# Packing of the row maxima moved from SyncE to ScalarE in a four-layer cross-attention kernel

## Chip, cores and metric

The kernel runs on one core of one Trainium2 chip. The metric is the device time of one execution in microseconds (us). Times of single runs of the kernel before are 1409.0 to 1412.35 us.

## What is computed

The input `x` is 8 batches of 112 query rows of 320 numbers, the context 8 batches of 375 tokens of 512 numbers. Four cross-attention layers follow one another, each with 20 heads of 16, an output projection, a bias and the residual. The first layer splits the context into four parts, each with key and value weights and a softmax of its own:

```python
q = _heads(hidden_states @ to_q_w)
h_txt = _sdpa(q, _heads(ehs_txt @ to_k_w), _heads(ehs_txt @ to_v_w))      # 77 tokens
h_obj = _sdpa(q, _heads(ehs_obj @ to_k_object_w), _heads(ehs_obj @ to_v_object_w))   # 4
h_oth = _sdpa(q, _heads(ehs_oth @ to_k_others_w), _heads(ehs_oth @ to_v_others_w))   # 4
h_ip = _sdpa(q, _heads(ehs_ip @ to_k_ip_w), _heads(ehs_ip @ to_v_ip_w))   # 290
out = (_merge(h_txt) + _merge(h_obj) + _merge(h_oth) + _merge(h_ip)) @ to_out_w + to_out_b + residual
```

The second has 367 text tokens and 8 others under a mask that is made from boxes, the third 77 and 298 tokens, the fourth 371 text tokens and 4 others, whose scores take a term from the normalised mean context under each row's probabilities (here the norms of those 4 tokens are needed).

## The kernel before, in words

The work is 32 units, u = 8 x layer + batch. Layers 0 and 2 have two long segments in a score row (77 tokens and the rest), layers 1 and 3 one. The groups of 4 tokens ("small") are treated apart.

A unit's front on TensorE (PE): the key and value projections of the context into two PSUM banks ("kv" pieces: K 0 to 2, then V), the query projection Q (L896) into the bank `misc`, 20 score matmuls, one for each head (L910). K and Q are split into three bf16 parts: ScalarE (ACT) makes the first and second, VectorE (DVE) the remainder and the third of Q, GpSimd (POOL) the third of K. SyncE (SP) packs these parts by DMA into `k_packed` and `q_packed`: for K 6 transfers of 16 heads (L690) and 12 of the last 4 heads (L693, L694), for Q 12 (L705, L706). DVE takes the row maxima of each score matmul (L1358), one for each segment, into `neg_max`.

Then the maxima become extra rows of `q_packed`, so that the back scores come out with the maximum already taken off. PE transposes `neg_max` (L916), ACT copies the first bf16 part into `max_parts` (`maxima` of ACT, by L1075), DVE makes the remainder (L1365), and SP's `pack_m` (L712) writes 4 rows of `q_packed`, one DMA of 1x20x112 for each segment and part:

```python
def pack_m(u, part):
    sp.wait_ge([m1_ready, m2_ready][part], u + 1)
    for s in range(2):
        row, first = PROWS + 2 * s + part, H * min(s, len(SEGS[layer(u)]) - 1)
        sp.dma_start(QP[u % 3][row:row + 1, :, :], MP[first:first + H, part, :]).then_inc(m_packed, 16)
```

A unit's back: 15 groups of transposed scores (`back_scores`, L942; the first waits for `m_packed` of all four DMAs), exponentials on ACT (L1163), probabilities times values (L968, L971), the sums of heads (H, L1012), the division on DVE, a transposition together with the small tokens' part (T, L1022 and L1025) and the output projection (R, L1036). In layers 0, 1 and 3 the small scores go another way: DVE and ACT make small probabilities, PE transposes them ("t", L922).

Once at the start, and twice later, `setup` projects the small tokens' keys and values (X, L768; Xt, L778) through `misc`; SP stores the values to DRAM ("small", L676) and ACT loads them back repeated (`load_small_v`, "l", L1196, which waits for that store for each layer's first unit). "mask" is the chain on DVE that makes layer 1's mask (L1271 to L1280); "N" is the norms of layer 3's small tokens (PE L784, DVE L1300 on, ACT square root L1106). ACT also issues each context load ("L", L1080, 750 KB), two units ahead.

The order on each engine comes from `make_plan`: each step has an engine, a cost in us, a place in time, the steps that it comes after, and a lag until others may see it. A list scheduler (`Plan.run`) takes, whenever an engine is free, the ready step with the earliest place. A kind's steps stay in order among themselves. PE, ACT, DVE, POOL and SP then run their lists in that order; waits are by semaphores. So a cost or lag that is changed in the plan moves instructions on all engines.

Of the kernel before, what the change touches and what calls it, by code (L numbers as in the profile page):

```python
# [8 lines left out]
ALU = mybir.AluOpType  # L9
# [55 lines left out]
def batch(u):  # L65
    return u % B
# [97 lines left out]
class Plan:  # L164
# [8 lines left out]
    def __init__(self):  # L173
        self.steps, self.next, self.chain = {}, {}, {}
        self.takes, self.leaves, self.begin = {}, {}, {}

    def add(self, engine, kind, u, n, us, place, after, chain=None, lag=0.15):
# [7 lines left out]
        self.steps[key] = (engine, us, lag, place, after)  # L185
        return key

    def run(self):
# [6 lines left out]
        free = {e: 0.0 for e in ("PE", "ACT", "DVE", "POOL", "SP")}  # L195
        ready = {e: [] for e in free}
# [13 lines left out]
        while any(ready.values()):  # L210
# [17 lines left out]
            free[e] = end  # L228
            order[e].append((end,) + key[1:])
# [13 lines left out]

LANDED = {"kip": 7.5, "k": 10.0, "q": 12.0, "v": 14.0, "vip": 16.5, "context": 19.0, "small": 30.0}


def make_plan():
# [15 lines left out]
    def follow(engine, kind, u, n, us, after, chain=None, lag=0.12, then=0.0):  # L263

        base = max([place.get(a[1:], 0.0) if a[0] == "PE" else plan.steps[a][3] for a in after if a] + [0.0])
        return add(engine, kind, u, n, us, base + then, after, chain, lag)
# [12 lines left out]
    def unit_front(u):  # L279

        l = layer(u)
        if u < 2:
            context = None
        else:
            p = len(PIECES[layer(u - 2)]) - 1
            context = add("ACT", "L", u, 0, 0.5, slots[u - 2], [("PE", "kv", u - 2, (p, parts_of(u - 2, p) - 1))], lag=5.0)
        weights = past("SP", "W", l) if batch(u) == 0 else None
        packs = []
        for p, (kind, i) in enumerate(PIECES[l]):
# [15 lines left out]
            if kind == "K":  # L305
# [27 lines left out]
        for r, part in enumerate(QORDER):  # L333
            packed = follow("SP", "q", u, r, 0.9, [(one, two, three)[part], free], lag=3.2)
# [5 lines left out]
        m = pe("M", u, 0, 0.12, [top, past("SP", "M2", u - 1)])  # L340
        plan.takes[m] = "misc"
        one = follow("ACT", "M", u, 0, 0.3, [m, past("SP", "M2", u - 1)])
# [27 lines left out]
    def unit_back(u):  # L370
# [6 lines left out]
        if small_groups(u):  # L377
            loaded = add("ACT", "l", u, 0, 0.45 * small_groups(u), slots[u + 1] + 8.0,
                         [past_small("POOL", "w", u), past("SP", "small", [0, 1, 1, 2][l]) if batch(u) == 0 else None], lag=3.0)
# [58 lines left out]
    def setup(i):  # L438
# [8 lines left out]
        follow("SP", "small", i, 0, 0.5, [copied], lag=3.0)  # L447
# [8 lines left out]
    for u in range(UNITS):  # L456
        if u == 1:
            follow("DVE", "mask", 0, 0, 2.5, [("PE", "Xt", 0, 0)], then=60.0)
# [4 lines left out]
        if u == 7:  # L463
            norms = pe("N", 0, 0, 0.25, [("DVE", "mask", 0, 0)])
# [39 lines left out]
def build(nc, ins, out_t):  # L504
    dram_vs = nc.dram_tensor("small_v", (5, B, 4, C), F32, kind="Internal").ap()
    with ExitStack() as ctx:
# [40 lines left out]
        MX = sb("neg_max", [SQ, 4 * H])  # L547
# [90 lines left out]
        def _(sp):  # L638
# [69 lines left out]
            def pack_m(u, part):  # L708
                sp.wait_ge([m1_ready, m2_ready][part], u + 1)
                for s in range(2):  # L710
                    row, first = PROWS + 2 * s + part, H * min(s, len(SEGS[layer(u)]) - 1)
                    sp.dma_start(QP[u % 3][row:row + 1, :, :], MP[first:first + H, part, :]).then_inc(m_packed, 16)  # L712

            for _, kind, u, n in SYNC:
# [4 lines left out]
                elif kind in ("M1", "M2"):  # L719
                    pack_m(u, int(kind[1]) - 1)  # L720
# [35 lines left out]
        def _(pe):  # L756
# [169 lines left out]
            def back_scores(u, k):  # L926
                g, c = k // NT, k % NT
                if k == 0:
# [4 lines left out]
                    pe.wait_ge(m_packed, 64 * (u + 1))  # L933
# [139 lines left out]
        def _(act):  # L1073
# [92 lines left out]
            def maxima(u):  # L1166
                ns = len(SEGS[layer(u)])
                act.wait_ge(m_ready, u + 1)
                if u:
                    act.wait_ge(m_packed, 64 * u)  # L1170
                copy(MP[0:ns * H, 0, :], MI[0:ns * H, 0:SQ]).then_inc(m1_ready, 1)
# [34 lines left out]
            for _, kind, u, n in SCALAR:  # L1206
# [38 lines left out]
        def _(dve):  # L1245
# [95 lines left out]
            def max_of(u, h):  # L1341
# [365 lines left out]
```

## Time and profile before

| | |
|---|---|
| median of 3 runs | 1409.71 us (1409.0 to 1412.35) |
| the profiled execution | 1408.63 us |
| its span in the profile | 1406.8 us |
| mean granted clock of TensorE | 0.971 |
| PE, DVE, ACT, POOL busy | 94%, 54%, 33%, 16% of the span |
| DMA | 146855 packets, 110.74 MB |

The span is the time between the first and the last instruction on the engines; 1.8 us lie around it. In the rows further below a time is in us from the span's start; "L712" is line 712 of the kernel; out<-in are tiles; what stands in brackets at a row's end is the idle time just before the instruction and what ended it. "PEclk" is the granted clock as a share of full speed.

### The profile page before, as it was taken

The numbers are of one execution on the slowest core, as the hardware profiler recorded it, in microseconds if no ns is written. First come the engines' busy times: TensorE is split into PE (matmuls) and PEld (weight loads), VectorE is DVE, ScalarE is ACT, GpSimd is POOL, SyncE is SP. The second block draws the span as 40 slices with busy tenths as digits, with TensorE's granted clock in tenths as the row PEclk, the third lists the DMA queues.
The fourth block names the chain that finished last, engine by engine and source line by source line (L and its number), as shares of the span: only waits on it lengthen the run. The fifth ranks groups of instructions, "written<-read, shape, count | busy, mean of one in ns | idle before, by whom it ended". The sixth has DMA issues, their size and how long they took to land.

```text
span 1406.8 us, 31383 instructions
## 1 busy us (share of the span) xinstructions
PE 1317.6 (94%) x12323; PEld 949.2 (67%) x12323; DVE 755.9 (54%) x2585; ACT 459.0 (33%) x991; POOL 222.3 (16%) x387
## 2 busy tenths in 40 slices
PE   6499899999999999899999999999999999999985
PEld 5277787777777777677777776776656666665553
DVE  1265566566666666454555554555555555556533
ACT  1133333334344443333333333331313213132221
POOL 1111011111211111110000000012221222222221
PEclk9699999999999999999999999999999999999997
DMA  9777255569566656544555556451404324040000
GB/s 277 144 132 136 46 84 89 83 107 152 95 103 94 92 88 106 105 74 83 76 77 77 77 78 88 70 80 37 64 24 61 52 33 70 15 62 2 8 6 5
DMA packets 146855, 110.74 MB, mean 79 GB/s; under 512 B 88512, under 2 KB 146708, under 8 KB 146708
## 3 DMA queue, kind: packets, MB, share of 16 engines
q1 hardware_dynamic: 120580, 77.76, 39.0%
q10 hardware_dynamic: 26128, 30.97, 7.8%
q8 instruction: 98, 1.61, 0.6%
q14 instruction: 49, 0.40, 0.1%
HBM read 46.71 MB, written 1.35 MB: 34 GB/s over the span
## 4 chain that ended last, share of the span: by engine, by line
PE 76%; SPq 15%; DMA 4%; issue 2%; ACT 1%; DVE 1%; POOL 1%; POOLq 0%; DVEq 0%; ACTq 0%
PE kv L987 13%; PE kv L872 10%; PE scores L910 7%; PE kv L856 7%; PE scores_t L942 7%; PE o_acc L971 6%; PE misc L1036 5%; PE misc L896 4%; SPq L693 4%; SPq L694 4%; PE kv L848 3%; PE kv L878 3%; DMA q_packed<-max_parts 2%; SPq L712 2%; PE kv L866 2%
## 5 line engine op out<-in xcount | busy, mean ns | idle before, releaser
L1358 DVE TENSOR_REDUCE neg_max<-scores 112x1 f32<-112x77 f32 (+2 forms) x960 | 357.3, 405 | 62.0 <-PE scores L910 61.6
L1163 ACT ACTIVATE probs<-scores_t 128x448 f32<-128x448 f32 (+3 forms) x480 | 248.0, 543 | 421.0 <-PE scores_t L942 351.7
L942 PEld LDWEIGHTS scores_t<-q_packed,k_packed 100*128 100x128 bf16 (+3 forms) x1920 | 148.1, 112 | 94.1 <-DMA q_packed<-max_parts 28.9
L942 PE MATMUL scores_t<-q_packed,k_packed 100*128 100x112 bf16 (+3 forms) x1920 | 172.5, 216 | 36.3 <-DMA q_packed<-max_parts 26.1
L910 PE MATMUL scores<-k_packed,q_packed 96*112 96x375 bf16 x640 | 201.7, 333 | 1.5 <-DVE neg_max L1358 0.9
L987 PE MATMUL kv<-probs,gram 128*128 128x448 f32 (+1 forms) x480 | 199.5, 551 | 0.0
L1581 POOL TENSOR_TENSOR k_parts<-k_rest,k_parts 128x367 bf16<-128x367 f32 (+3 forms) x96 | 71.1, 741 | 513.6 <-ACT k_parts L1075 482.5
L1356 DVE COPY small_scores<-scores 112x8 f32<-112x8 f32 (+1 forms) x480 | 76.3, 159 | 136.5 <-PE scores L910 133.9
L987 PEld LDWEIGHTS kv<-probs,gram 128*128 128x128 f32 (+1 forms) x480 | 84.8, 186 | 76.6 <-issue 71.5
L1428 DVE TENSOR_TENSOR gp<-kv,probs 128x448 f32<-128x448 f32 (+1 forms) x120 | 75.0, 625 | 105.3 <-PE kv L987 105.2
L1618 POOL TENSOR_TENSOR gp<-gp 128x448 f32<-128x448 f32 x80 | 90.4, 1130 | 255.0 <-DVE gp L1428 255.0
L971 PE MATMUL o_acc<-probs,v 128*22 128x112 f32 (+3 forms) x3840 | 124.2, 262 | 0.0
L872 PE MATMUL kv<-wb_v,ctx 128*128 128x320 f32 (+2 forms) x384 | 122.4, 441 | 0.0
L872 PE MATMUL kv<-wa_vip,ctx 128*128 128x320 f32 (+2 forms) x384 | 120.1, 438 | 0.0
L910 PEld LDWEIGHTS scores<-k_packed,q_packed 96*112 96x112 bf16 x640 | 81.0, 130 | 51.8 <-issue 28.8
L971 PEld LDWEIGHTS o_acc<-probs,v 128*22 128x22 f32 (+3 forms) x3840 | 91.2, 102 | 23.7 <-issue 21.4
L856 PE MATMUL kv<-ctx,wb_k 128*128 128x367 f32 (+1 forms) x256 | 90.1, 477 | 0.0
L1075 ACT ACTIVATE k_parts<-kv 128x367 bf16<-128x367 f32 (+3 forms) x96 | 41.1, 428 | 138.7 <-PE kv L856 68.4
L856 PE MATMUL kv<-ctx,wa_kip 128*128 128x290 f32 (+1 forms) x256 | 75.9, 430 | 7.8 <-DMA ctx<-in_ctx 7.8
L1036 PEld LDWEIGHTS misc<-o_t,wo 128*128 128x128 f32 x576 | 75.8, 208 | 6.4 <-issue 1.7
L872 PEld LDWEIGHTS kv<-wa_vip,ctx 128*128 128x128 f32 (+2 forms) x384 | 67.2, 187 | 18.7 <-issue 0.7
L872 PEld LDWEIGHTS kv<-wb_v,ctx 128*128 128x128 f32 (+2 forms) x384 | 65.9, 186 | 18.1 <-issue 1.3
(131 smaller groups left out, 1543.0 us busy)
## 6 DMA issues: line engine op xcount, KB each, us to landing
k_packed<-k_parts SPq DMA_DIRECT2D x192, 187.5 KB, 7.0
ctx<-in_ctx ACTq DMA_DIRECT2D x32, 750.0 KB, 5.0
q_packed<-q_parts SPq DMA_DIRECT2D x192, 56.0 KB, 5.7
k_packed<-k_parts SPq DMA_DIRECT2D x192, 23.5 KB, 3.8
k_packed<-k_parts SPq DMA_DIRECT2D x192, 23.4 KB, 3.7
small_v_rep<-small_v ACTq DMA_DIRECT2D x40, 100.0 KB
q_packed<-q_parts SPq DMA_DIRECT2D x192, 14.0 KB, 5.3
q_packed<-max_parts SPq DMA_DIRECT2D x128, 4.4 KB
```

Source lines behind the costliest of these rows:

```text
L856: last = mm(dst[:, t0:t1], w[:, k, c0:c0 + 128], ct[:, k, t0:t1], start=(k == 0), stop=(k == NCK - 1))
L872: last = mm(dst[0:r, 0:C], ct[:, k, 128 * i:128 * i + r], w[:, k, :], start=(k == 0), stop=(k == NCK - 1))
L910: mm(SB_[n % 2][0:SQ, 0:T], QP[u % 3][0:PROWS, h, :], KP[u % 3][0:PROWS, h, :], start=True, stop=True).then_inc(s_ready, 1)
L942: last = mm(ST[n % 2][0:r, j * SQ:(j + 1) * SQ], KP[u % 3][0:XROWS, h, 128 * c:128 * c + r], QP[u % 3][0:XROWS, h, :], start=True, stop=True)
L971: last = mm(OT[32 * j:32 * j + VW, o0:o0 + SQ], VA[u % 3][0:r, c, 4 * g + j, :], pt[0:r, c, j * SQ:(j + 1) * SQ], start=(c == 0), stop=(c ...
L987: m = mm(dst[0:r, 0:4 * SQ], GM[u % 3][j][0:rj, 128 * (i - j):128 * (i - j) + r], PT[gn % 2][0:rj, j, :], start=(j == 0), stop=(j == i))
L1036: last = mm(MI[:, t * SQ:(t + 1) * SQ], WO[l][:, k, c0:c0 + 128], OTF[:, k, :], start=(k == 0), stop=(k == NT - 1))
L1163: nc.scalar.activation(PT[gn % 2][0:r, c, :], ST[n % 2][0:r, 0:4 * SQ], ACT.Exp, scale=SCALE).then_inc(exp_done, 1)
L1356: v.tensor_copy(dst, src[0:SQ, MAIN[l]:MAIN[l] + 4 * m].rearrange("p (g n) -> p g n", g=m))
L1358: last = v.tensor_reduce(MX[:, s * H + h:s * H + h + 1], src[0:SQ, t0:t1], AX.X, ALU.max, negate=True)
L1428: v.tensor_tensor(ZT[gn % 2][0:r, i, :], KVB[BANK["g", u, k]][0:r, 0:4 * SQ], PT[gn % 2][0:r, i, :], ALU.mult).then_inc(z_ready, 1)
L1618: g_.tensor_tensor(zt[0:r, 0, :], zt[0:r, 0, :], zt[0:r, i, :], ALU.add) \
```

## The change

SP's `pack_m` goes; ACT gets one. It issues one DMA for each part, which writes that part's rows of both segments at once (2x20x112 from 40 partitions), so `m_packed` counts 32 for each unit and not 64. In layers with one segment DVE copies the 20 maxima once more, so that 40 rows are always there. Before its first transfer ACT waits until the back scores of unit u - 3, which read the same buffer of `q_packed`, are done.

The planner no longer gives a DMA a fixed lag: `moves` is the time that the transfer takes on its engine's queue, the queue's time is added up from `LOADED` on, and a step lands 1.8 us after the queue is through. The mask comes after unit 0's last row maximum, the norms after unit 6's Q.

```diff
+            if key in self.moves:
+                queue[e] = max(queue[e], end) + self.moves[key]
+                lag = queue[e] + 1.8 - end
...
+LOADED = {"SP": 29.0, "ACT": 16.0}
...
-            context = add("ACT", "L", u, 0, 0.5, slots[u - 2], [("PE", "kv", u - 2, (p, parts_of(u - 2, p) - 1))], lag=5.0)
+            context = add("ACT", "L", u, 0, 0.5, slots[u - 2], [("PE", "kv", u - 2, (p, parts_of(u - 2, p) - 1))],
+                          moves=3.2)
...
-                                        [three, past("PE", "b", u - 3, CHUNKS - 1)], lag=6.5 if i == 1 else 4.0)
+                                        [three, past("PE", "b", u - 3, CHUNKS - 1)], moves=1.1 if i == 1 else 0.6)
...
-            packed = follow("SP", "q", u, r, 0.9, [(one, two, three)[part], free], lag=3.2)
+            packed = follow("SP", "q", u, r, 0.9, [(one, two, three)[part], free], moves=0.5)
...
-        follow("SP", "M1", u, 0, 0.9, [one], lag=2.0)
-        follow("SP", "M2", u, 0, 0.9, [two], lag=2.0)
+        follow("ACT", "M1", u, 0, 0.45, [one, free], lag=0.1, moves=0.1)
+        follow("ACT", "M2", u, 0, 0.45, [two], "M1", moves=0.1)
...
-            b = pe("b", u, k, 0.21, [("SP", "M2", u, 0), ring("b", u * CHUNKS + k - 2),
+            b = pe("b", u, k, 0.21, [("ACT", "M2", u, 0), ring("b", u * CHUNKS + k - 2),
...
-        follow("SP", "small", i, 0, 0.5, [copied], lag=3.0)
+        follow("SP", "small", i, 0, 0.5, [copied], moves=0.3)
...
-            follow("DVE", "mask", 0, 0, 2.5, [("PE", "Xt", 0, 0)], then=60.0)
+            follow("DVE", "mask", 0, 0, 2.5, [("DVE", "s", 0, H - 1)], then=1.0)
...
-            norms = pe("N", 0, 0, 0.25, [("DVE", "mask", 0, 0)])
+            norms = pe("N", 0, 0, 0.25, [("DVE", "mask", 0, 0), ("PE", "Q", 6, 0)])
...
-            def pack_m(u, part):
-                sp.wait_ge([m1_ready, m2_ready][part], u + 1)
-                for s in range(2):
-                    row, first = PROWS + 2 * s + part, H * min(s, len(SEGS[layer(u)]) - 1)
-                    sp.dma_start(QP[u % 3][row:row + 1, :, :], MP[first:first + H, part, :]).then_inc(m_packed, 16)
...
-                    pe.wait_ge(m_packed, 64 * (u + 1))
+                    pe.wait_ge(m_packed, 32 * (u + 1))
...
+                copy(MP[:, 0, :], MI[0:2 * H, 0:SQ]).then_inc(m1_ready, 1)
+
+            def pack_m(u, part):
+
+                if part == 0:
+
+                    if u > 2:
+                        act.wait_ge(st_ready, CHUNKS * (u - 2))
+                act.wait_ge([m1_ready, m2_ready][part], u + 1)
+                act.dma_start(QP[u % 3][PROWS + part:XROWS:2, :, :], MP[:, part, :]).then_inc(m_packed, 16)
...
+                if h == H - 1 and len(SEGS[l]) == 1:
+
+                    step(last)
+                    last = v.tensor_copy(MX[:, H:2 * H], MX[:, 0:H])
                 last.then_inc(s_used, 1)
```

In the order of instructions three places matter. The first is unit 10, in layer 1. On SP the four transfers of the maxima stood behind the twelve pieces of a unit's last K, of which the last two are shown (before):

```order
L693 DMA k_packed<-k_parts 16x4x188
L694 DMA k_packed<-k_parts 16x4x187
L712 DMA q_packed<-max_parts 1x20x112 x4
L690 DMA k_packed<-k_parts 16x8x750 x6
L705 DMA q_packed<-q_parts 16x8x224
L706 DMA q_packed<-q_parts 16x4x112
```

Now they stand on ACT, two to a unit, behind that unit's context load (L1081) and its own copy of the maxima:

```order
L1164 ACTIVATE probs<-scores_t 128x448
L1164 ACTIVATE probs<-scores_t 111x448
L1076 ACTIVATE v<-kv 111x20x16
L1081 DMA ctx<-in_ctx 128x4x375
L1076 ACTIVATE max_parts<-misc 40x112
L1185 ACTIVATE small_exp<-small_exp 112x160
L1180 DMA q_packed<-max_parts 2x20x112 x2
L1076 ACTIVATE k_parts<-kv 128x367
L1076 ACTIVATE k_parts<-k_rest 128x367
L1076 ACTIVATE o_t<-misc 128x336
```

SP's list has no such row any more. In units 16 to 22 the context load stands behind the two transfers, in units 2, 3, 6 and 7 copies of K or V stand between them, as here in unit 7:

```order
L1081 DMA ctx<-in_ctx 128x4x375
L1185 ACTIVATE small_exp<-small_exp 112x160
L1076 ACTIVATE max_parts<-misc 40x112
L1180 DMA q_packed<-max_parts 2x20x112
L1076 ACTIVATE k_parts<-kv 128x367 x2
L1180 DMA q_packed<-max_parts 2x20x112
L1076 ACTIVATE k_parts<-k_rest 128x367
L1076 ACTIVATE o_t<-misc 128x336
```

The second place is the beginning on PE. Before, the query projection of unit 1 (the second L896 here comes behind unit 0's last values, L872) came first, then the small tokens (L768), with the norms (L784) behind their transposition (L778):

```order
L872 MATMUL kv<-wa_vip,ctx 111x320 x4
L896 MATMUL misc<-xt,wq 128x112 x9
L768 MATMUL misc<-wb_k,gram 32x320
L768 MATMUL misc<-wb_v,gram 32x320
L768 MATMUL misc<-k_packed,gram 32x320 x2
```

So L768 stands behind that Q. At the end of the same piece on PE, before:

```order
L768 MATMUL misc<-wb_k,gram 32x320
L768 MATMUL misc<-wb_v,gram 32x320
L768 MATMUL misc<-k_packed,gram 32x320 x2
L778 MATMUL misc<-ident,gram 128x64 x3
L784 MATMUL misc<-gram,ones 112x128
L896 MATMUL misc<-xt,wq 128x112 x9
L768 MATMUL misc<-wb_k,gram 32x320 x2
```

Now L769 (the same operation) comes directly behind the values of unit 0, and no norms stand behind L779:

```order
L873 MATMUL kv<-wa_vip,ctx 128x320 x8
L873 MATMUL kv<-wa_vip,ctx 111x320 x4
L769 MATMUL misc<-wb_k,gram 32x320
L769 MATMUL misc<-wb_v,gram 32x320
L769 MATMUL misc<-k_packed,gram 32x320 x2
```

No Q stands between. The end of the same piece on PE is now:

```order
L769 MATMUL misc<-wb_k,gram 32x320
L769 MATMUL misc<-wb_v,gram 32x320
L769 MATMUL misc<-k_packed,gram 32x320 x2
L779 MATMUL misc<-ident,gram 128x64 x3
L897 MATMUL misc<-xt,wq 128x112 x9
L769 MATMUL misc<-wb_k,gram 32x320 x2
```

Unit 1's query projection (the L897 behind L779) has moved behind the small tokens, and the norms have gone to unit 6. On SP the pieces of unit 1's Q, which stood ahead of unit 0's K pieces, stand behind them, and the store of the small tokens' values stands behind two weight loads.

The third place is the end of unit 0 on DVE. Before, the small scores and the next unit's remainders followed the last maximum:

```order
L1358 TENSOR_REDUCE neg_max<-scores 112x1 x2
L1392 TENSOR_REDUCE small_max<-small_scores 112x40
L1393 TENSOR_TENSOR small_exp<-small_scores,small_max 112x160
L1312 TENSOR_TENSOR k_rest<-kv,k_parts 128x367
L1339 TENSOR_TENSOR q_parts<-q_rest,q_parts 128x336
L1401 TENSOR_REDUCE small_sum<-small_exp 112x40
L1402 RECIPROCAL small_rec<-small_sum 112x40
L1407 TENSOR_TENSOR small_probs<-small_exp,small_rec 112x160
L1365 TENSOR_TENSOR max_parts<-misc,max_parts 40x112
```

Now the mask (L1282 to L1291) stands there, ahead of the small probabilities (L1414 on) and of the remainder of the maxima (L1379):

```order
L1369 TENSOR_REDUCE neg_max<-scores 112x1 x2
L1405 TENSOR_REDUCE small_max<-small_scores 112x40
L1406 TENSOR_TENSOR small_exp<-small_scores,small_max 112x160
L1282 TENSOR_SCALAR inside<-boxes,grid 112x32 x4
L1284 TENSOR_TENSOR inside<-inside 112x32 x3
L1285 TENSOR_SCALAR ip_mask<-inside 112x8x4
L1286 TENSOR_REDUCE any_inside<-inside 112x8
L1287 TENSOR_SCALAR ip_mask<-any_inside 112x8x4
L1291 TENSOR_TENSOR gram<-gram 128x128
L1414 TENSOR_REDUCE small_sum<-small_exp 112x40
L1415 RECIPROCAL small_rec<-small_sum 112x40
L1420 TENSOR_TENSOR small_probs<-small_exp,small_rec 112x160
L1379 TENSOR_TENSOR max_parts<-misc,max_parts 40x112
```

What moved is the mask, from the beginning to between the last maximum and everything that unit 0's back needs.

## Rows read from the trace of the kernel before

**Rows 1.** The page: busy time of each engine, share of the span, instructions.
```profile
PE 1317.6 (94%) x12323; PEld 949.2 (67%) x12323; DVE 755.9 (54%) x2585; ACT 459.0 (33%) x991; POOL 222.3 (16%) x387
```

**Rows 2.** TensorE's waits: who waits, for what, us in all, times, longest.
```profile
PE scores_t L942 <- DMA q_packed<-max_parts: 26.1, 14, 5.7
```

**Rows 3.** Timeline of TensorE, 5 of the 14: start, us, instruction, idle before.
```profile
143.69 0.37 PE L942 MATMUL scores_t<-q_packed,k_packed 100*128 100x112 bf16 x4 [4.01 <-DMA q_packed<-max_parts]
...
440.64 0.37 PE L942 MATMUL scores_t<-q_packed,k_packed 100*128 100x112 bf16 x4 [1.26 <-DMA q_packed<-max_parts]
...
570.95 0.56 PE L942 MATMUL scores_t<-q_packed,k_packed 100*128 100x112 bf16 x4 [5.71 <-DMA q_packed<-max_parts]
...
754.36 0.37 PE L942 MATMUL scores_t<-q_packed,k_packed 100*128 100x112 bf16 x4 [1.41 <-DMA q_packed<-max_parts]
...
860.20 0.37 PE L942 MATMUL scores_t<-q_packed,k_packed 100*128 100x112 bf16 x4 [2.12 <-DMA q_packed<-max_parts]
```

**Rows 4.** Timeline of ScalarE, VectorE and SP in unit 19; chain of waits.
```profile
745.96 0.26 ACT L1075 ACTIVATE max_parts<-misc 40x112 bf16<-40x112 f32 x1 [1.82 <-PE misc L916]
...
746.25 0.27 DVE L1365 TENSOR_TENSOR max_parts<-misc,max_parts 40x112 bf16<-40x112 f32 x1
...
750.07 3.10 SPq L712 DMA_DIRECT2D q_packed<-max_parts  x4
...
752.46 1.85 DMA q_packed<-max_parts
```

**Rows 5.** Stretches: us, busy PE, PEld, DVE, ACT, POOL, granted clock, DMA share, GB/s.
```profile
144.00:148.00 4.00, 4.00 (x29) 3.96 (x28) 0.50 (x2) 0.67 (x2) 0.00 (x0) 0.57 0.43 89
...
860.50:864.50 4.00, 4.00 (x18) 3.07 (x15) 1.68 (x5) 1.54 (x3) 0.00 (x0) 0.60 0.00 0
```

**Rows 6.** Timeline of ScalarE in unit 10, and one stretch of it.
```profile
431.90 0.40 ACTq L1080 DMA_DIRECT2D ctx<-in_ctx  x1
...
432.82 0.25 ACT L1075 ACTIVATE max_parts<-misc 20x112 bf16<-20x112 f32 x1 [0.49 <-PE misc L916]
...
434.00:436.00 2.00, 2.00 (x13) 1.43 (x12) 1.32 (x5) 0.14 (x1) 0.00 (x0) 1.00 1.06 372
```

**Rows 7.** The page's SP queue; ACT issues of L1196 (ns min/median/max, first, last).
```profile
q1 hardware_dynamic: 120580, 77.76, 39.0%
...
L1196 ACTq DMA_DIRECT2D small_v_rep<-small_v x40: 743/773/1534, 52.5 to 1309.2; - x40
```

**Rows 8.** The beginning: timelines of TensorE, SP and ScalarE, chain of waits.
```profile
31.47 2.16 PE L896 MATMUL misc<-xt,wq 128*128 128x112 f32 x18
43.01 0.71 PE L768 MATMUL misc<-wb_k,gram 128*32 128x320 f32 x1 [9.38 <-DVE q_rest L1335]
...
72.26 0.34 PE L910 MATMUL scores<-k_packed,q_packed 96*112 96x375 bf16 x1 [0.53 <-DMA k_packed<-k_parts]
...
47.62 0.68 SPq L668 DMA_DIRECT2D k_packed<-segments  x1
...
52.51 2.35 ACTq L1196 DMA_DIRECT2D small_v_rep<-small_v  x2
...
63.90 0.45 ACT L1075 ACTIVATE q_parts<-misc 128x336 bf16<-128x336 f32 x1 [7.49 <-issue]
...
59.65 12.48 DMA k_packed<-k_parts
```

**Rows 9.** Mask and the end of unit 0: timelines of VectorE and TensorE.
```profile
50.18 2.10 DVE L1271 TENSOR_SCALAR inside<-boxes,grid 112x32 f32<-112x32 f32 x4
...
94.84 0.59 DVE L1358 TENSOR_REDUCE neg_max<-scores 112x1 f32<-112x77 f32 x2
...
54.34 0.77 PE L784 MATMUL misc<-gram,ones 128*112 128x128 f32 x2 [5.65 <-DVE gram L1280]
...
97.41 1.01 PE L862 MATMUL kv<-ctx,wa_k 128*128 128x77 f32 x8
```

**Rows 10.** Timeline of ScalarE: the norms' table load.
```profile
54.89 1.28 ACT L1106 ACT_TABLE_LOAD   x1 [6.89 <-issue]
```

More of the change, by code:

```diff
@@ L174, in __init__, with add @@
         self.steps, self.next, self.chain = {}, {}, {}
-        self.takes, self.leaves, self.begin = {}, {}, {}
-    def add(self, engine, kind, u, n, us, place, after, chain=None, lag=0.15):
+        self.takes, self.leaves, self.begin, self.moves = {}, {}, {}, {}
+    def add(self, engine, kind, u, n, us, place, after, chain=None, lag=0.15, moves=None):
         key = (engine, kind, u, n)
@@ L185, in add @@
         self.steps[key] = (engine, us, lag, place, after)
+        if moves is not None:
+            self.moves[key] = moves
         return key
@@ L195, in run @@
         free = {e: 0.0 for e in ("PE", "ACT", "DVE", "POOL", "SP")}
+        queue = dict(LOADED)
         ready = {e: [] for e in free}
@@ L261, in pe, with follow @@
                    "late" if kind in ("T", "R") else "values" if kind in ("n", "g") else None, lag)
-    def follow(engine, kind, u, n, us, after, chain=None, lag=0.12, then=0.0):
+    def follow(engine, kind, u, n, us, after, chain=None, lag=0.12, then=0.0, moves=None):
         base = max([place.get(a[1:], 0.0) if a[0] == "PE" else plan.steps[a][3] for a in after if a] + [0.0])
-        return add(engine, kind, u, n, us, base + then, after, chain, lag)
+        return add(engine, kind, u, n, us, base + then, after, chain, lag, moves)
     def past(engine, kind, u, n=0):
@@ L339, in unit_front @@
                                                        past("DVE", "h2", u - 3)] if h == 0 else []))
-        m = pe("M", u, 0, 0.12, [top, past("SP", "M2", u - 1)])
+        m = pe("M", u, 0, 0.12, [top, past("ACT", "M2", u - 1)])
         plan.takes[m] = "misc"
-        one = follow("ACT", "M", u, 0, 0.3, [m, past("SP", "M2", u - 1)])
+        one = follow("ACT", "M", u, 0, 0.3, [m, past("ACT", "M2", u - 1)])
         two = follow("DVE", "M", u, 0, 0.3, [one])
         plan.leaves[two] = m
-        follow("SP", "M1", u, 0, 0.9, [one], lag=2.0)
-        follow("SP", "M2", u, 0, 0.9, [two], lag=2.0)
+        follow("ACT", "M1", u, 0, 0.45, [one, free], lag=0.1, moves=0.1)
+        follow("ACT", "M2", u, 0, 0.45, [two], "M1", moves=0.1)
         if l < 2:
@@ L378, in unit_back @@
             loaded = add("ACT", "l", u, 0, 0.45 * small_groups(u), slots[u + 1] + 8.0,
-                         [past_small("POOL", "w", u), past("SP", "small", [0, 1, 1, 2][l]) if batch(u) == 0 else None], lag=3.0)
+                         [past_small("POOL", "w", u), past("SP", "small", [0, 1, 1, 2][l]) if batch(u) == 0 else None], moves=0.7)
             ready = follow("POOL", "w", u, 0, 0.9 * small_groups(u), [loaded, past_small("PE", "T", u)], then=6.0)
@@ L1166, in maxima @@
             def maxima(u):
-                ns = len(SEGS[layer(u)])
                 act.wait_ge(m_ready, u + 1)
                 if u:
-                    act.wait_ge(m_packed, 64 * u)
-                copy(MP[0:ns * H, 0, :], MI[0:ns * H, 0:SQ]).then_inc(m1_ready, 1)
+                    act.wait_ge(m_packed, 32 * u)
+                copy(MP[:, 0, :], MI[0:2 * H, 0:SQ]).then_inc(m1_ready, 1)
[5 more added lines that the diff above has]
+                act.dma_start(QP[u % 3][PROWS + part:XROWS:2, :, :], MP[:, part, :]).then_inc(m_packed, 16)
             def small_exp(u):
```

12 lines of the change are left out of this document (5 added, 7 removed).

## The prediction

> **What bounds the kernel now.** I read the page's busy times first, then TensorE's waits, its timeline, the chain of waits, and the granted clock in short stretches. TensorE (PE) is busy for 1317.6 of the span's 1406.8 us, no other engine over 54% [rows 1]. So the time is PE's work plus PE's waits, and a change off PE pays only where PE waits. Of those waits the largest group is the first back score of a unit (L942), which waits for the packed maxima: 26.1 us in 14 waits, the longest 5.7 [rows 2]. They lie from 143.69 (4.01 us) to 860.20 (2.12) [rows 3]; in layer 3 there are none.
>
> Unit 19 shows why one comes about [rows 4]. The maxima's first part is ready at 745.96 + 0.26 = 746.22, the second at 746.25 + 0.27 = 746.52. Their four transfers are issued on SP from 750.07 to 753.17 only, since SP takes its list in order and was issuing K pieces, and the last needs 1.85 us more to land. So of the 7.8 us from 746.52 to PE's 754.36, 3.5 are SP's queue and 3.1 four issues; PE stood for the last 1.41 only [rows 3].
>
> A long wait costs twice. After the one at 143.69 the granted clock averages 0.57 over 4 us, after the last 0.60 [rows 5]: part of the work runs at 1.2 GHz, not 2.4. That is 4 x 0.43 = 1.7 us and 4 x 0.40 = 1.6. Five waits of 1.85 us or more are followed by such a stretch, the shorter ones by none.
>
> **The change part by part.**
>
> *Maxima by ACT, two transfers for four.* ACT's own copies make the first part, and VectorE's 0.27 us the second, so ACT can issue right behind them. One ACT issue of a small transfer takes 0.77 us [rows 7]. In unit 19's case the second would be issued by about 747.8, and with 1.85 us to land be there at 749.7, 3.3 us ahead of 752.95 (754.36 less 1.41), where PE would have begun. In layer 1 it is closer: in unit 10 the maxima are copied at 432.82, the second issue would end near 434.9, and PE, unstalled, begins at 440.64 - 1.26 = 439.38 [rows 3, 6]: 4.5 us left for landing. I remove all 26.1 us, and the clock's 5 x 1.7 = 8.5 with it.
>
> *What stands in the new queue.* In units 8 to 14 the context load is issued on ACT just ahead (431.90), and it fills the DMA engines, at a share of 1.06 in 434 to 436 [rows 6]. A piece behind it lands late: between nothing and a wait as unit 10 has now (1.26). I take 0.4 for each of 7 units, 2.8, nearer nothing since 4.5 us are more than twice the 1.85. In units 2, 3, 6 and 7 copies of the next K or V (which wait for PE) stand between the two issues: between nothing and 1.26 again; I take 0.8 for each, 3.2. Together **+6.0**, ends 0 and 13.9.
>
> *ACT's extra issues.* Two of 0.77 us in each unit, 1.5 us on an engine that is busy for 33% [rows 1]. In layer 3 no wait pays for it: +0.5, ends 0 and 3. The extra copy of 20 columns on VectorE in layers 1 and 3 is below the 0.27 of [rows 4], 16 times, on the way to maxima that have 3.3 us or more of slack: nothing. Once that slack is gone it is 4.3. SP loses four issues of 3.1 us per unit [rows 4]; K and Q pieces go out earlier, but PE's scores wait for none of them after the beginning, so I count nothing.
>
> *The beginning.* Now PE runs the projection of unit 1's Q at 31.47 (ending 33.63), and L768, which needs the same bank misc, then waits 9.38 us until DVE has read it, to 43.01; SP's next loads wait for L768 (47.62), and behind them stand K's pieces, of which the one at 59.65 takes 12.48 us to land; the first scores start at 72.26 [rows 8]. The new order puts L768 ahead of that Q. It can start at 31.5 to 33.6, finishes its 4.6 us (43.01 to 47.62) by 36 to 38, and SP goes on about 9.4 us earlier; four pieces of unit 1's Q leave the stretch too, 0.77 us each, 3.1. The most is 12.5. Against it: the store of the small tokens' values now stands behind two weight loads on SP, and ACT's reload of them (52.51, 2.35 us) waits for the store, with the copy of the next Q (now unit 2's at 63.90, then unit 1's) behind it on ACT, and PE's second L768 behind that. Issued near 41, landing 12.48 later at the worst, it would let ACT go on at 55.8, 8.1 us earlier than now. I take the middle, **-10**. With one Q less ahead of it, a later Q comes to lie where PE is bound: 2.16 us [rows 8], **+2.2**.
>
> *The mask.* Its chain on VectorE begins at 50.18 and ends with L1280, for which PE waits until 54.34 [rows 9]: 4.1 us. It now stands between unit 0's last maximum (94.84 + 0.59 = 95.43) and the work on which unit 0's probabilities and maxima depend. PE has kv work to 98.42 [rows 9]; then it waits for the transposed small probabilities, and no other rows of unit 0 can go. I take 3.9 us of the 4.1 and the clock's 1.7 behind so long a wait, **+5.6**; ends 0 (other scores fill it) and 5.8.
>
> *The norms.* They leave the beginning (PE waited 5.65 us there, inside the stretch counted above) for unit 6, with a table load of 1.28 us on ACT [rows 10] and a second one to go back. ACT's 2.6 us are mostly covered by PE's queue: **+0.8**, ends 0 and 4.3 (2.6 and a clock's 1.7).
>
> **The sum.** -26.1 - 8.5 + 6.0 + 0.5 - 10 + 2.2 + 5.6 + 0.8 = -29.5. The profiled execution took 1408.63, so 1379.1. The median of the runs, 1409.71, is 1.08 above it: **1380**.
>
> **The rivals.**
>
> *A. The new piece itself is slow (slower).* It has 40 rows of 224 bytes. SP's queue spends 0.39 x 16 x 1406.8 / 120580 = 0.073 us on a packet [rows 7]; if all 40 go through one engine, one behind the other, a piece takes 2.9 us, and shared with SP's packets on the same engine 5.8. It decides where the second piece lands over 4.5 us after its issue in layer 1. Then units 8 to 14 wait 2.9 us and lose 1.7 to the clock, 7 x 4.6 = 32; units 2, 3, 6, 7 the same, 4 x 4.6 = 18; units 16 to 22 about 1 each, 7; less the 6.0 counted, +51: **1431**. For it: the context load in front. Against it: the profile's old pieces landed 1.85 us after issue in the middle of SP's traffic. The Trainium skill ("DMA: Bandwidth & Descriptors", section "Why a DMA increments its semaphore by 16 and not by 1") speaks against the change here: a transfer uses the largest number of engines up to 16 that divides the slowest dimension of both sides, so 10 for the old 1x20x112 from 20 partitions and 2 for the new 2x20x112 from 40. By an estimate from that, 20 packets stand on each of two engines, 1.5 us instead of 0.15; no row of the profile shows the number of engines. Chance 0.07.
>
> *B. The beginning is not gained.* The loads fill the DMA engines, and K's pieces land by bytes, not by when they were issued; the 12.48 us of [rows 8] speak for it, the idle 9.38 us before them against it. Then 1380 + 10 = **1390**. Chance 0.14.
>
> *C. The order of units 0 to 4 and 6 to 11 is worse on PE.* PE's list is written anew there, and two new waits like that at 143.69, 4.01 + 1.7 each, add 11.4: **1391**. Nothing in the profile shows them; the mask is the likeliest place. Chance 0.12.
>
> *D. The transfers are not what it says.* If the maxima land as late as now since ACT is held up as SP was, 26.1 + 8.5 stay and 6.0 + 0.5 aren't added: -10 + 2.2 + 5.6 + 0.8 = -1.4, **1408**. Against it: ACT is 33% busy. Chance 0.04.
>
> **How the numbers follow.** The forecast has 0.63. About 0.3% (4.2 us) is what a measurement tells from no change: below 1405.5 lie the forecast, B and C, 0.89; within it D, 0.04; above A, 0.07. The range goes from **1364** (1380, less 2.5 for the beginning, 5.6 for the mask, 6.0 for the waits and 1.3 for norms and layer 3 is 1364.6) up to **1398** (the upper ends of the waits, +7.9, and with them the norms' and layer 3's 6.0, or B or C with part of these); it leaves out A, D and the far parts of the rest.
>
> **What would show it.** Right: the wait of L942 for the packed maxima under 7 us, spread over layer 1; no half-clock stretch after units 16 to 22; first scores near 62; a hole in PE near 89 with VectorE in the mask's lines; PE busy about as now less 8. Wrong: the same wait at 3 us or more in units 8 to 14 (A); first scores after 69 (B); new waits of PE in units 0 to 11 for anything else (C); the maxima's transfers issued on ACT over 4 us after their copies (D).

## The result and the profile after

The changed kernel takes 1387.58 us (median of 4 runs, 1383.4 to 1388.11), the kernel before, timed beside it, 1411.03 (4 runs). The ratio is 0.9828, with a 95% interval of 0.9804 to 0.9853: 23.5 us faster. The profiled execution took 1387.93 us with a span of 1386.1; against the span of 1406.8 before, 20.7 us are gone, and the sums below are made against these two.

The page's line of busy times, and TensorE's waits: who waits, for what, us in all, times, longest. The kernel's lines have moved by one on TensorE (L942 is now L943).

```profile
PE 1312.1 (95%) x12323; PEld 945.0 (68%) x12323; DVE 755.3 (54%) x2601; ACT 456.7 (33%) x991; POOL 222.6 (16%) x387
...
PE scores_t L943 <- DMA q_packed<-max_parts: 8.7, 2, 4.9
...
PE scores L911 <- DMA q_packed<-q_parts: 4.3, 1, 4.3
...
PE misc L923 <- DVE max_parts L1379: 1.7, 1, 1.7
```

The wait of [rows 2] fell from 26.1 us in 14 places to 8.7 in two, PE's busy time by 5.5 [rows 1]. Where the time went shows in five stretches of both kernels, cut at the transposition of the maxima (L916, now L917) of units 0, 8, 14 and 23. The columns are those of [rows 5]. First the kernel before, then the changed one:

```profile
0.00:97.14 97.14, 64.83 (x365) 46.83 (x366) 29.14 (x106) 18.02 (x36) 12.14 (x42) 0.84 0.90 197
97.14:372.81 275.67, 268.21 (x3023) 209.18 (x3022) 169.24 (x673) 107.54 (x242) 37.99 (x94) 0.99 0.59 98
372.81:558.20 185.39, 182.88 (x1902) 136.56 (x1900) 115.26 (x394) 79.30 (x180) 29.29 (x71) 1.00 0.59 92
558.20:893.27 335.07, 317.10 (x3374) 247.20 (x3371) 172.87 (x572) 122.66 (x264) 27.09 (x45) 0.97 0.52 82
893.27:1406.80 513.53, 484.56 (x3668) 309.44 (x3666) 269.34 (x841) 131.47 (x271) 115.79 (x135) 0.97 0.26 39
```

```profile
0.00:90.78 90.78, 60.51 (x345) 43.93 (x346) 23.60 (x92) 14.45 (x31) 12.11 (x42) 0.87 0.98 209
90.78:377.58 286.80, 273.23 (x3029) 211.98 (x3028) 171.79 (x688) 111.08 (x245) 37.80 (x93) 0.98 0.56 93
377.58:563.30 185.72, 184.66 (x1917) 138.30 (x1914) 116.42 (x401) 78.45 (x180) 29.93 (x72) 1.00 0.62 96
563.30:871.98 308.68, 308.68 (x3375) 241.58 (x3371) 172.96 (x574) 121.42 (x264) 27.13 (x45) 1.00 0.56 88
871.98:1386.10 514.12, 485.04 (x3668) 309.17 (x3666) 270.52 (x849) 131.27 (x271) 115.64 (x135) 0.97 0.25 39
```

The beginning gained 6.4 us, units 0 to 7 lost 11.1, units 8 to 13 stayed (+0.3), units 14 to 22 gained 26.4, and layer 3 with the end lost 0.6. In units 14 to 22 PE is busy for the whole 308.68 us at a granted clock of 1.00. So there what the transfer was moved for came in full: 18.0 us of waits, and 8.4 us of PE's busy time, with the clock at 1.00 instead of 0.97. Something in units 0 to 7 took 11 us back.

Unit 19 and unit 10 on the timelines of ScalarE and TensorE, which answer [rows 3, 4, 6]:

```profile
732.48 0.26 ACT L1076 ACTIVATE max_parts<-misc 40x112 bf16<-40x112 f32 x1 [1.80 <-PE misc L917]
732.83 1.30 ACTq L1180 DMA_DIRECT2D q_packed<-max_parts  x2
...
739.31 0.36 PE L943 MATMUL scores_t<-q_packed,k_packed 100*128 100x112 bf16 x4
```

```profile
439.07 0.39 ACTq L1081 DMA_DIRECT2D ctx<-in_ctx  x1
439.97 0.26 ACT L1076 ACTIVATE max_parts<-misc 40x112 bf16<-40x112 f32 x1 [0.47 <-PE misc L917]
...
440.31 1.43 ACTq L1180 DMA_DIRECT2D q_packed<-max_parts  x2
...
446.36 0.36 PE L943 MATMUL scores_t<-q_packed,k_packed 100*128 100x112 bf16 x4
```

Both parts are issued within 1.8 us of the copy's start, and the first back score, 5.2 and 4.6 us after the issues, has no wait in its brackets, in unit 10 too, behind the context load. The two waits that are left lie in units 1 and 6. TensorE's timeline, two steps of the chain of waits, and the stretches (columns as above) behind and ahead of them:

```profile
141.64 0.55 PE L943 MATMUL scores_t<-q_packed,k_packed 100*128 100x112 bf16 x4 [4.90 <-DMA q_packed<-max_parts]
...
319.96 0.55 PE L943 MATMUL scores_t<-q_packed,k_packed 100*128 100x112 bf16 x4 [3.84 <-DMA q_packed<-max_parts]
...
133.80 7.79 DMA q_packed<-max_parts
...
313.18 6.73 DMA q_packed<-max_parts
...
133.00:142.00 9.00, 4.10 (x30) 3.45 (x29) 1.05 (x5) 1.07 (x3) 1.67 (x2) 0.94 1.14 126
312.00:319.00 7.00, 4.12 (x31) 2.99 (x29) 3.50 (x14) 1.83 (x4) 3.78 (x8) 0.96 1.07 369
...
141.00:145.00 4.00, 3.36 (x14) 2.54 (x15) 1.35 (x6) 1.09 (x2) 0.00 (x0) 0.50 0.99 95
319.00:323.50 4.50, 3.54 (x19) 3.55 (x20) 0.00 (x0) 0.54 (x1) 0.00 (x0) 0.50 1.03 147
```

In both the second piece needs 6.7 to 7.8 us from its issue to its landing, the DMA engines are full (shares of 1.14 and 1.07), and behind the wait PE runs at 1.2 GHz, which costs another 4 x 0.5 = 2.0 and 4.5 x 0.5 = 2.25 us. What fills the engines stands on SP's timeline, unit 3's first K pieces in unit 1 and layer 2's weights in unit 6; there ScalarE also had two copies of K, which wait for PE, between the two parts (the second is shown):

```profile
131.31 4.11 SPq L699 DMA_DIRECT2D k_packed<-k_parts  x6
...
308.97 0.59 SPq L649 DMA_DIRECT2D wa_k<-in_L_k  x1
...
310.70 0.89 SPq L649 DMA_DIRECT2D wa_vip<-in_L_vip  x1
```

```profile
309.47 0.70 ACTq L1180 DMA_DIRECT2D q_packed<-max_parts  x1
...
313.17 0.48 ACT L1076 ACTIVATE k_parts<-kv 128x367 bf16<-128x367 f32 x1 [2.32 <-PE kv L857]
313.18 0.66 ACTq L1180 DMA_DIRECT2D q_packed<-max_parts  x1
```

The beginning and the end of unit 0, which answer [rows 8, 9]: timelines of TensorE and VectorE, and one stretch.

```profile
31.63 0.46 PE L769 MATMUL misc<-wb_k,gram 128*32 128x320 f32 x1
...
52.34 0.75 PE L769 MATMUL misc<-wb_k,gram 128*32 128x320 f32 x2 [14.17 <-DVE q_rest L1346]
...
62.72 0.53 PE L911 MATMUL scores<-k_packed,q_packed 96*112 96x375 bf16 x1 [4.28 <-DMA q_packed<-q_parts]
...
93.80 0.36 PE L923 MATMUL misc<-ident,small_probs 112*80 112x112 f32 x2 [1.74 <-DVE max_parts L1379]
...
89.69 1.10 DVE L1282 TENSOR_SCALAR inside<-boxes,grid 112x32 f32<-112x32 f32 x4
...
62.70:69.20 6.50, 6.48 (x20) 5.08 (x21) 2.48 (x10) 1.32 (x3) 2.37 (x3) 0.50 0.52 91
```

The first scores come at 62.72 instead of 72.26, 9.5 us earlier, but the next 6.5 us run at half clock, behind a wait of 4.28, and give 6.5 x 0.5 = 3.25 back. Before, the clock was 1.00 in the 6.5 us from 72.20.

### The profile page after: what moved, and what is told of

Same layout as the page of the kernel before. It is cut to its first block, busy times and chain, and to the rows that moved or that the text cites. A ratio compares the mean times of both kernels' runs of the same rounds, so it can differ in the third digit from the quotient of the medians.

```text
span 1386.1 us, 31365 instructions
## 1 busy us (share of the span) xinstructions
PE 1312.1 (95%) x12323; PEld 945.0 (68%) x12323; DVE 755.3 (54%) x2601; ACT 456.7 (33%) x991; POOL 222.6 (16%) x387
## 4 chain that ended last, share of the span: by engine, by line
PE 88%; SPq 4%; DVE 2%; DMA 2%; ACT 1%; issue 1%; POOL 1%; ACTq 1%; POOLq 0%; DVEq 0%
PE kv L873 14%; PE kv L988 14%; PE kv L857 10%; PE scores L911 8%; PE o_acc L972 7%; PE scores_t L943 7%; PE misc L1037 4%; PE misc L897 4%; PE kv L849 3%; PE kv L879 3%; PE kv L867 2%; PE o_acc L969 2%; PE kv L863 2%; PE misc L1026 2%; PE misc L1023 2%; PE scores_t L1013 1%
## 5 line engine op out<-in xcount | busy, mean ns | idle before, releaser
L943 PEld LDWEIGHTS scores_t<-q_packed,k_packed 100*128 100x128 bf16 (+3 forms) x1920 | 149.0, 113 | 75.0 <-issue 18.5
L943 PE MATMUL scores_t<-q_packed,k_packed 100*128 100x112 bf16 (+3 forms) x1920 | 173.4, 216 | 19.4 <-DMA q_packed<-max_parts 8.7
## 6 DMA issues: line engine op xcount, KB each, us to landing
k_packed<-k_parts SPq DMA_DIRECT2D x192, 187.5 KB, 6.9
k_packed<-k_parts SPq DMA_DIRECT2D x192, 23.5 KB, 3.8
```

What stands on the lines that cost most here:

```text
L943: last = mm(ST[n % 2][0:r, j * SQ:(j + 1) * SQ], KP[u % 3][0:XROWS, h, 128 * c:128 * c + r], QP[u % 3][0:XROWS, h, :], start=True, stop=True)
```

## Experiments

Theory 1 was that the gain is the transfer's place, theory 2 that the timetable makes it. Two runs took them apart.

**The transfer alone.** The changed kernel with the fixed lags, the early mask and the early norms of the kernel before:

```diff
-            packed = follow("SP", "q", u, r, 0.9, [(one, two, three)[part], free], moves=0.5)
+            packed = follow("SP", "q", u, r, 0.9, [(one, two, three)[part], free], lag=3.2)
...
-        follow("ACT", "M1", u, 0, 0.45, [one, free], lag=0.1, moves=0.1)
-        follow("ACT", "M2", u, 0, 0.45, [two], "M1", moves=0.1)
+        follow("ACT", "M1", u, 0, 0.45, [one, free], lag=2.0)
+        follow("ACT", "M2", u, 0, 0.45, [two], "M1", lag=2.0)
...
-            follow("DVE", "mask", 0, 0, 2.5, [("DVE", "s", 0, H - 1)], then=1.0)
+            follow("DVE", "mask", 0, 0, 2.5, [("PE", "Xt", 0, 0)], then=60.0)
...
-            norms = pe("N", 0, 0, 0.25, [("DVE", "mask", 0, 0), ("PE", "Q", 6, 0)])
+            norms = pe("N", 0, 0, 0.25, [("DVE", "mask", 0, 0)])
```

> Only the transfer is moved: ScalarE's queue, one piece for each part, the extra copy; the timetable keeps its fixed lags, the mask and the norms stay in the beginning. Theory 1 (the gain is the transfer's place): the back scores' wait for the packed maxima, 26.1 us before, falls below 10 us, units 14 to 22 give back about 26 us with their half-clock stretches, the first scores stay at 72, and the time is 1378 to 1388 us. Theory 2 (the timetable makes the gain, since it places the pieces around the queues' traffic): ScalarE's issues come late or behind full queues, at least 10 us of the wait stay, and the time is 1392 to 1402 us.

It takes 1383.56 us (4 runs, 1383.05 to 1384.3; ratio 0.9820, interval 0.9791 to 0.9849), 4 us less than the whole change; the two ratios, 0.9820 and 0.9828, don't tell the kernels apart, the profiled spans are 1382.5 and 1386.1. TensorE's wait and two stretches, up to unit 0's maxima and on to unit 8's:

```profile
PE scores_t L942 <- DMA q_packed<-max_parts: 4.9, 1, 4.9
...
0.00:97.28 97.28, 64.58 (x365) 46.70 (x366) 29.10 (x106) 18.13 (x36) 12.15 (x42) 0.82 0.89 195
97.28:374.77 277.49, 269.99 (x3023) 210.19 (x3022) 169.24 (x674) 106.88 (x241) 38.17 (x94) 0.98 0.59 98
```

The beginning is that of before, units 0 to 7 take 277.5 us and not the 286.8 of the changed kernel, and only unit 1 waits. Units 14 to 22 take 308.67 us here too. Theory 1 holds; unit 1's wait of 4.9 comes without any of the other edits.

**The timetable alone.** The changed kernel with `pack_m` back on SyncE, four transfers of one row, and all the rest kept:

```diff
-        follow("ACT", "M1", u, 0, 0.45, [one, free], lag=0.1, moves=0.1)
-        follow("ACT", "M2", u, 0, 0.45, [two], "M1", moves=0.1)
+        follow("SP", "M1", u, 0, 0.9, [one], moves=0.1)
+        follow("SP", "M2", u, 0, 0.9, [two], moves=0.1)
```

> The reverse: the queue-counting timetable, late mask and late norms, but four transfers of one row on SyncE as before. Theory 1: the beginning is about 6 us shorter up to unit 0's maxima, the wait for the packed maxima stays at 20 us or more, the time is 1398 to 1408 us. Theory 2: the timetable alone takes 15 us or more off the wait, the time is 1385 to 1395 us.

It takes 1422.24 us (5 runs, 1414.62 to 1423.61; ratio 1.0088, interval 1.0059 to 1.0117): slower than before, which neither theory had. TensorE's wait, and the longest of the 17, in unit 6, where SP's list has layer 2's weights ahead of the maxima:

```profile
PE scores_t L951 <- DMA q_packed<-max_parts: 33.2, 17, 9.0
...
324.93 0.56 PE L951 MATMUL scores_t<-q_packed,k_packed 100*128 100x112 bf16 x4 [8.98 <-DMA q_packed<-max_parts]
```

So without the move the new order loses 14 us. I had expected it to be worth something in any case; its beginning is 8.0 us shorter up to unit 0's maxima (89.11), and what it gains there is lost again in the units behind.

**The shape of the piece.** Rival A said that a piece of two rows passes through few DMA engines. Two kernels cut each piece in two, so that both have four issues for a unit: one by rows (1x20x112, as before the change), one by heads (2x10x112, for which the maxima's columns are put in another order).

```diff
-                act.dma_start(QP[u % 3][PROWS + part:XROWS:2, :, :], MP[:, part, :]).then_inc(m_packed, 16)
+                for s in range(2):
+                    row = PROWS + 2 * s + part
+                    act.dma_start(QP[u % 3][row:row + 1, :, :], MP[H * s:H * s + H, part, :]).then_inc(m_packed, 16)
```

> The changed kernel with each piece of two rows cut into two transfers of one row of 20 heads (four issues on ScalarE for a unit). Two waits of the back scores are left in the changed kernel, 4.9 us in unit 1 and 3.8 us in unit 6, where the piece took 7.8 and 6.7 us to land. Theory A (a piece of two rows goes through few DMA engines, and stands there behind others' packets): both waits fall below 1.5 us though there are two issues more, and the time falls by 6 to 11 us to 1377 to 1382 us. Theory B (the engines are all full in these two places, and any piece lands late): both waits stay within 1 us of 4.9 and 3.8, or grow by the two issues (1.3 us), and the time stays at 1386 to 1391 us.

```diff
+                for j in range(2):
+                    act.dma_start(QP[u % 3][PROWS + part:XROWS:2, 10 * j:10 * j + 10, :],
+                                  MP[20 * j:20 * j + 20, part, :]).then_inc(m_packed, 16)
```

> The control for the run before: also two transfers for each part, of the same bytes, but each of both rows and 10 heads (2x10x112). Theory A (what counts is how many rows a transfer is divided over): no better than the changed kernel, waits of 4 us or more in units 1 and 6, 1386 to 1391 us. If smaller or more transfers are what helps, it does as well as the one cut by rows.

By rows it takes 1398.67 us (5 runs, 1396.42 to 1402.32), by heads 1393.22 (4 runs, 1392.69 to 1395.11): both slower than the changed kernel. Unit 1's wait, first by rows, then by heads, and in each the start of unit 3's K pieces on SP ahead of it:

```profile
132.37 3.78 SPq L699 DMA_DIRECT2D k_packed<-k_parts  x6
...
145.49 0.56 PE L943 MATMUL scores_t<-q_packed,k_packed 100*128 100x112 bf16 x4 [7.69 <-DMA q_packed<-max_parts]
```

```profile
131.22 4.11 SPq L705 DMA_DIRECT2D k_packed<-k_parts  x6
...
144.26 0.56 PE L949 MATMUL scores_t<-q_packed,k_packed 100*128 100x112 bf16 x4 [7.61 <-DMA q_packed<-max_parts]
```

Theory A falls, and my theory B was too kind as well. From the K pieces' first issue to the back scores it is 141.64 - 131.31 = 10.3 us with two transfers, and 13.1 and 13.0 with four, whether a transfer covers one row or two. Two transfers more cost 2.7 to 2.8 us there, of which their issues explain 1.7 by rows and 1.3 by heads. In unit 6 the wait is 5.92 us by rows and 3.82 by heads, against 3.84: there too the rows don't help. Most of the rest of the loss is ScalarE's: in layer 3, where no wait for the maxima is at stake, the kernel by rows loses 9.4 us (0.72 us for each issue at the least) and the one by heads 6.1 (0.61). VectorE's remainders of K come later there, and PE waits for them 6.4 us in 5 places and 4.6 us in 4, where the changed kernel has no such wait.

**Holding the large transfers back.** Theory H: where SP's queue has large transfers in flight, a piece on ScalarE's queue lands late. SP waits at the two places until the maxima have landed:

```diff
                 if r == 0:
+                    if u == 3 and i == 1:
+                        sp.wait_ge(m_packed, 32 * 2)
...
                         sp.wait_ge(kv_ready, piece_base(B * (u - 1)))
+                    if u == 2:
+                        sp.wait_ge(m_packed, 32 * 7)
```

> The changed kernel, but SyncE holds two groups of large transfers back until the maxima have landed: unit 3's first K pieces (which were issued just ahead of unit 1's maxima) and layer 2's weights (which were issued just around unit 6's). Theory H (a transfer on ScalarE's queue waits for its turn behind what SyncE's queue has in flight): the waits of 4.9 and 3.8 us fall below 1.5 us each, the half-clock stretches behind them go, and the time is 1373 to 1379 us. Rival (these two land late for another reason, or the held transfers make other waits): 1385 us or more.

1374.89 us (4 runs, 1371.2 to 1375.84; ratio 0.9763, interval 0.9739 to 0.9787), 12.7 us below the changed kernel; PE's waits for the maxima are gone from the list. SP's and ScalarE's timelines show how fast the pieces land when they are alone:

```profile
128.23 1.28 ACTq L1184 DMA_DIRECT2D q_packed<-max_parts  x2
...
130.88 3.78 SPq L701 DMA_DIRECT2D k_packed<-k_parts  x6
```

SP was released by the landing: 130.88 - 129.51 = 1.4 us after the last issue, against 7.2 (141.64 - 134.41) with the K pieces in flight. In unit 6 it is 1.4 us as well (weights from 302.34, last issue until 300.94), though the copies of K still stand between the two parts, and a context load of 750 KB still goes out 4.0 us ahead of the first part on ScalarE's queue, as in the changed kernel (305.51 to 309.47). So without SP's transfers in flight neither wait comes about; the copies and the context load alone make none. By what rule the DMA engines share themselves out, this doesn't show.

**The mask and the norms.** First both as early as before, then the mask alone, with the counted queues and ScalarE's transfers kept (the edits are the last two of the first diff).

> The changed kernel with mask and norms asked for as early as before (counted queues and ScalarE's transfers stay). Theory E (late mask and norms cost where they are now, and VectorE and PE have idle time in the beginning, 36 to 51 us): first scores stay at 62 to 64, the 1.7 us hole before the small probabilities in unit 0 goes, and the time is 1380 to 1385 us. Rival: they stand in the bank misc ahead of the second small-token projection, the first scores come at 66 or later and the time is 1388 to 1393 us.

> The changed kernel with the mask alone asked for as early as before; the norms stay in unit 6. It parts the gain of the run with both early (1376.5 us against 1387.6). If the late mask cost it (VectorE's chain in unit 0, and what follows), the time is 1375 to 1380 us and the 1.7 us hole of unit 0 is gone. If the norms cost it, by moving copies of K between the two maxima transfers of unit 6, the wait of 3.8 us and the half clock in unit 6 stay, and the time is 1382 to 1386 us.

Both early: 1376.45 us (4 runs, 1373.69 to 1376.84), 11.1 below the changed kernel and better than I had expected. The mask alone: 1382.24 (1380.9 to 1384.77). Between these medians the late mask costs 5.3 us and the late norms 5.8. The ratios (0.9828, 0.9812 and 0.9773, each with an interval of some 0.003 to either side) part the first two poorly, so the parting rests on the traces. With the mask early the 1.74 us hole of unit 0 is gone, and PE's stretch from unit 0's maxima to unit 1's takes 36.70 us and not 41.54 (first the changed kernel, then the mask alone early). Unit 6's wait stays, at 3.82:

```profile
90.78:132.32 41.54, 37.37 (x403) 26.79 (x402) 24.95 (x102) 15.13 (x34) 6.17 (x17) 1.00 0.52 95
...
89.86:126.56 36.70, 36.33 (x402) 26.81 (x401) 22.34 (x92) 15.00 (x34) 5.65 (x17) 1.00 0.58 106
...
312.90 0.37 PE L943 MATMUL scores_t<-q_packed,k_packed 100*128 100x112 bf16 x4 [3.82 <-DMA q_packed<-max_parts]
```

With the norms early too, unit 6's wait is gone as well, since ScalarE then issues both parts in one go, at 300.78, ahead of the weights (from 304.55):

```profile
300.44 0.26 ACT L1076 ACTIVATE max_parts<-misc 40x112 bf16<-40x112 f32 x1 [1.80 <-PE misc L917]
...
300.78 1.43 ACTq L1180 DMA_DIRECT2D q_packed<-max_parts  x2
...
304.55 0.58 SPq L649 DMA_DIRECT2D wa_k<-in_L_k  x1
```

**What of the timetable is good.** The kernel with the transfer alone, in whose plan unit 1's Q may begin only after the small tokens:

```diff
-        if u == 0:
-            plan.begin[q] = LANDED["q"]
+        if u < 2:
+            plan.begin[q] = [LANDED["q"], 30.5][u]
```

> The kernel with the transfer moved only (1383.6 us), in whose order the small tokens' first projection comes ahead of unit 1's Q; mask and norms stay early. Theory E (the good part of the timetable is this one move): the first scores come at 62 to 65 and the time is 1375 to 1379 us. Rival: what the beginning gains is given back in units 0 to 3 at the lower clock, 1381 to 1385 us.

1375.57 us (4 runs, 1373.44 to 1376.75), 8.0 below the transfer alone, with the first scores at 62.11. It matches the counted timetable with mask and norms early (1376.45), which has the same order on PE at the beginning: so far as the times tell, the order of these two steps is all that the counting of the queues brought. With unit 3's K pieces held as well:

> The run before with unit 3's first K pieces held until unit 1's maxima have landed. Theory H: the wait of 4.9 us in unit 1 falls below 1.5, its half-clock stretch goes, and the time is 5 to 8 us below that of the run before, 1368 to 1373 us. Rival: no gain.

1369.96 us (4 runs, 1368.79 to 1372.83; ratio 0.9736, interval 0.9713 to 0.9758), 5.6 less, and PE's wait for the maxima is gone from its list. Last, layer 1's query and output weights behind unit 0's pieces:

```diff
+                plan.begin[key] = 95.0
```

> The best run so far (transfer moved only, small tokens first, unit 3's K pieces held; 1370.0 us) with layer 1's query and output weights loaded behind unit 0's K and Q pieces and not ahead of them. If unit 0's K pieces land by when they are issued, the first scores come 2.3 us earlier (four issues) or more, at 58 to 61, and the time is 1365 to 1369 us. If they land by bytes of other traffic, or PE's second small-token projection ends last, no change: 1369 to 1372 us.

1368.52 us (4 runs, 1367.46 to 1369.54; ratio 0.9712, interval 0.9689 to 0.9735). The time is in the range, but not by the way that I gave: the first scores come at 66.05, later and not earlier, since PE waits for unit 1's Q until 57.99, and the profiled spans of this run and the one before, 1367.2 and 1367.0, are alike. I take it for no gain. These two kernels are faster than both the kernel before and the changed one.

## Why the prediction was right, and where it was off

The measured time lies in the range and the direction held, but it is 7.6 us above the predicted 1380. Of the 29.5 us that the terms add up to, the profiled spans show 20.7. By stretches, units 0 to 7 lose 11.1 where the terms give 4.4: waits of 4.01, 0.79 and 0.92 and one stretch of clock (1.7) away, 3.2, 2.2, 5.6 and 0.8 added. The beginning gives 6.4 and not 10. Units 14 to 22 give 26.4 and not 24.8. By the prediction's own terms:

- **Waits and clock in layers 1 and 2: right.** For units 8 to 13 the terms give the 1.26 of unit 10 and 1.1 of unit 12 away and 2.8 back, +0.4; measured +0.3, though as a small rest and not as waits of 0.4. For units 14 to 22, 18.0 of waits and 6.8 of clock; the waits are as forecast, the clock gave 8.4. No half-clock stretch is left there.
- **The beginning: right up to the first scores.** -10 forecast, first scores 9.5 earlier. By unit 0's maxima 6.4 are left, since the first scores were followed by a half-clock stretch that I hadn't counted (3.25). The later Q (2.2) isn't in this stretch: PE now runs three Qs ahead of unit 0's maxima and before ran four, so the fourth falls to units 0 to 7.
- **"I remove all 26.1 us": wrong in unit 1.** Its wait was 4.01 [rows 3] and is 4.90, with its half clock. I had reasoned from unit 19, where SP's queue held the pieces up before they were issued; in unit 1 SP's K pieces are in flight, and hold them up after. The trace of the kernel before had it, on SP's timeline:

```profile
132.84 2.49 SPq L690 DMA_DIRECT2D k_packed<-k_parts  x4
135.38 3.11 SPq L712 DMA_DIRECT2D q_packed<-max_parts  x4
```

The maxima's issues ended at 138.49 there, behind four K pieces, and PE began 5.2 us later, at 143.69. SP's four issues less, which I put at nothing, work against the change in this place: rid of them, SP sends all six K pieces from 131.31 on.

- **The landing of 1.85 us: misread, and not the same in every unit.** The 1.85 [rows 4] run from the start of the last issue (752.46 to 754.31); from its end, 753.17, from which I counted them, it is 1.1. Counted so, it is 1.4 when nothing else moves and 7.2 in unit 1.
- **Residual waits in units 2, 3, 6 and 7, and the norms: the place right, the sizes off.** I named copies of K between the two issues and put 0.8 on each of four units, and 0.8 for the norms: 4.0. Three units have no wait, the fourth 3.84 with a half clock of 2.25, because the copies put the second part among the weights. The late norms cost 5.8, which is this same wait.
- **The mask: right in sum, by another way and partly by luck.** 5.6 forecast, 4.8 in the stretch shown above (5.3 between the medians). The hole that I gave 3.9 is 1.74, and the clock stays at 1.00 (90.78 to 132.32). PE idles 3.8 us longer there than with the mask early; most of the rest is a second hole, of 2.07 us at 115.24 in unit 0's values, for which the trace names no cause. The run of the timetable alone keeps the late mask and hasn't this hole, but a clock of 0.96 in the same stretch, of 41.2 us. So only the first hole is shown to be the mask's.
- **Layer 3:** +0.5 forecast, +0.6 measured.

Of the rivals, C comes nearest: two long waits in units 0 to 11, which I had priced at 4.01 + 1.7 each; they are 4.90 + 2.0 and 3.84 + 2.25. But its sign was waits for anything but the maxima, I looked for them at the mask, and unit 1's wait is an old one that the change left. I gave it 0.12. The forecast, which had no waits of this size there, is right by its range. B is refuted by the first scores at 62.72. A is refuted for this kernel: the piece lands ahead of layer 1's back scores behind the context load, and one row to a transfer doesn't land earlier than two where it does land late. The Trainium skill's rule on the number of engines ("DMA: Bandwidth & Descriptors", section "Why a DMA increments its semaphore by 16 and not by 1") can't be seen directly in these traces; the times that I estimated from it, 1.5 us against 0.15, don't show. D is refuted: most issues end within 1.6 us of the copies, and the latest begin 3.8 us after them (units 6 and 7).

## What to carry to other kernels

A small transfer that the busiest engine waits for should not only leave the queue that issues large ones: look at what is in flight when it is issued, and hold that back until it has landed. When an edit comes with a new order, run the edit alone first; here the order as a whole brought nothing (1387.58 us with it, 1383.56 without), since of its three parts two lost and one won. Price a landing by the row with the fullest engines, not by a quiet one.

## What was not expected of the hardware

Transfers of 9 KB landed 1.4 us after their issue with the engines quiet (a share of 0.03 in the run that holds the K pieces back), 7.2 us after with 6 K pieces of 187.5 KB in flight on another queue. In that traffic the engines are full at 126 GB/s (a share of 1.14), in the stretch with the weights at 369 GB/s (1.07). Two transfers more on ScalarE's queue moved the landing in unit 1 by 2.7 to 2.8 us, whether each covered one row or two. That each transfer takes its turn behind those of the other queue would fit, but is argued only; no run here took the issue time apart from the turn. ScalarE's issue of a piece by heads took 0.61 us at the least, by rows 0.72.
